# Four taps in one ScalarE operation, one opening load, and new orders for an audio tower on eight cores

**Trace summary.** The page is one execution under the profiler, slowest core; times in us unless marked ns, Lnnn a source line. Parts: engine busy times, 40 slices in busy tenths (PEclk is TensorE's granted clock), DMA queues, the critical chain, the costliest instruction groups (busy, mean ns, idle before and its releaser), DMA issues.

```text
span 129.1 us, 3202 instructions; the slowest of 8 cores (122.8 to 129.1 us)
## 1 busy us (share of the span) xinstructions
PE 107.6 (83%) x1112; PEld 75.6 (59%) x1112; DVE 69.6 (54%) x169; ACT 49.5 (38%) x104; POOL 22.5 (17%) x38
## 2 busy tenths in 40 slices
PE   5649878798599999999599735999479999999970
PEld 5527545576389567887366435578237675655530
DVE  0007697977935206667902562476983648870540
ACT  4003287846452209830530421075063623336200
POOL 7930664803600000020000030011000030000000
PEclk9999999999855699999999996579999999999999
DMA  1999999999200000000000000000000000010001
GB/s 35 255 242 293 309 328 334 317 339 348 117 5 0 0 5 0 5 3 5 0 3 0 5 0 0 0 0 5 0 0 0 0 10 0 0 60 0 3 8 62
DMA packets 2035, 9.99 MB, mean 77 GB/s; under 512 B 224, under 2 KB 608, under 8 KB 1760
## 3 DMA queue, kind: packets, MB, share of 16 engines
q1 hardware_dynamic: 2016, 9.75, 24.0%
HBM read 9.37 MB, written 0.39 MB: 76 GB/s over the span
## 4 chain that ended last, share of the span: by engine, by line
PE 72%; issue 8%; DVE 7%; DMA 5%; ACT 5%; DVEq 0%; SPq 0%; ACTq 0%
PE bank L821 11%; PE bank L1014 9%; PE bank L858 9%; PE bank L989 8%; PE bank L805 8%; DMA c_first<-in_first 5%; PE bank L784 3%; PE bank L970 2%; ACT HT L406 2%; PE bank L898 2%; PE bank L1001 2%; PE bank L918 2%; PE bank L881 2%; PE bank L954 2%; PE bank L934 2%
## 5 line engine op out<-in xcount | busy, mean ns | idle before, releaser
L406 ACT ACTIVATE HT<-bank,c_first 128x368 f32<-128x368 f32 x32 | 16.1, 568 | 12.4 <-PE bank L805 12.3
L821 PE MATMUL bank<-HT,XB 128*64 128x56 f32 (+1 forms) x448 | 17.8, 234 | 1.8 <-issue 1.5
L821 PEld LDWEIGHTS bank<-HT,XB 128*64 128x64 f32 x448 | 15.9, 148 | 4.9 <-issue 4.1
L368 POOL TENSOR_TENSOR ry<-var,minus_half 94x4 f32<-94x4 f32 x4 | 4.0, 1008 | 66.7 <-DVE var L591 66.7
L989 PE MATMUL bank<-Z,c_experts 128*128 128x376 f32 x36 | 13.7, 486 | 1.9 <-DVE Z L644 1.3
L1014 PE MATMUL bank<-mixed,c_experts 128*128 128x376 f32 x36 | 13.6, 481 | 0.0
L487 ACT ACTIVATE hidden<-bank,c_mats 128x376 f32<-128x376 f32 x16 | 9.2, 572 | 10.5 <-PE bank L989 8.3
L747 DVE TENSOR_TENSOR mixed<-hidden,bank 128x376 f32<-128x376 f32 x16 | 8.5, 541 | 7.0 <-ACT hidden L487 3.6
L538 DVE TENSOR_TENSOR VT<-bank,WY 128x368 f32<-128x368 f32 x16 | 8.5, 539 | 6.2 <-PE bank L821 5.7
L858 PE MATMUL bank<-VT,c_mats 128*128 128x368 f32 x32 | 11.8, 526 | 0.0
L989 PEld LDWEIGHTS bank<-Z,c_experts 128*128 128x128 f32 x36 | 6.5, 189 | 6.6 <-issue 4.3
(11 more groups left out here) (126 smaller groups left out, 160.6 us busy)
## 6 DMA issues: line engine op xcount, KB each, us to landing
XB<-in_banded SPq DMA_DIRECT2D x4, 896.0 KB, 12.6
XT<-in_turned SPq DMA_DIRECT2D x4, 736.0 KB, 7.8
c_experts<-in_experts SPq DMA_DIRECT2D x1, 1152.0 KB, 18.3
c_mats<-in_mats SPq DMA_DIRECT2D x1, 1065.0 KB, 11.9
out<-h SPq DMA_DIRECT2D x2, 188.0 KB, 2.3
c_place<-in_place SPq DMA_DIRECT2D x1, 271.5 KB, 7.6
c_first<-in_first SPq DMA_DIRECT2D x1, 130.0 KB, 6.6
```

The lines of the kernel that those rows point to most:

```text
L406: act.activation(HT[z % 2][:, 2 * i:2 * i + 2, :], src, ACT.Abs, bias=cs["row_neg"]).then_inc(bc_read, 1)
L821: mm = pe.matmul(dst, XB[z][:, b, j, :], HT[z % 2][:, KP * h:KP * h + KP, W * b + w0:W * b + w1], start=True, stop=True, skip_group_check= ...
```

**Old kernel.**

- time, median of 3 runs: 132.32 us (131.41 to 132.98)
- profiled execution, its own time: 131.02 us
- its span, slowest core: 129.1 us
- spans of the eight cores: 122.8 to 129.1 us
- granted TensorE clock, mean of a core: 0.919 to 0.972
- busy on the slowest core: TensorE 107.6, VectorE 69.6, ScalarE 49.5, GpSimd 22.5 us
- chain that ended last: TensorE 72%, issue 8%, VectorE 7%, DMA 5%, ScalarE 5%

**Computes.**

```python
off = jnp.einsum('bwkc,ock->bow', xr, w_off) + b_off[None, :, None]
dy = off[:, 0::2]
dx = off[:, 1::2]
...
px = base[None] + dx
x0 = jnp.floor(px)
frac = px - x0
...
wy = jnp.maximum(0.0, 1.0 - jnp.abs(dy))
val = wy[:, None] * ((1.0 - frac)[:, None] * v0 + frac[:, None] * v1)
out = jnp.einsum('bckw,dck->bwd', val, w_def) + b_def
...
h = h + attn(layernorm(h))     # additive tanh estimate + scores, softmax, values
h = h + moe(layernorm(h))      # 8 experts, top 2, one shared expert
```

**Modification.**

- The broadcasts of four taps go to a pair of PSUM banks, two matmuls to each bank, and one ScalarE operation of 736 columns takes them: six `px` steps per quad in place of twelve, on two pairs in place of three banks.
- The small operands of the front and the first quad's input are one array, loaded in two halves ahead of everything else; the first half of the first `conv` waits for the first half only. The selectors are now expanded by VectorE and ScalarE together, and `shares` comes later on ScalarE.
- The order of SyncE's loads is written out like that of the other engines.
- `warm` steps stand between the steps of the attention too: 33 dummies in all, in place of 14.
- The orders of all engines are new. On TensorE `tok1` stands behind `est0.1`, where it stood ahead of `est0.0`; `est0.0` and `est0.1` stand among and behind the last `dense` steps.

```diff
-BCN = PXB + KP // 2
+XG = K // 4
+BCN = XG + KP // 4
...
+OPENING = [("wof", KP * 32), ("boff", 1), ("less_hi", 1), ("less_mid", 1), ("row_neg", 1), ("tapsel", 2 * K), ("selm", 128),
+           ("rowbase", W), ("rowband", W)]
+OPEN = sum(n for _name, n in OPENING)
 PACKS = {
-    "first": [("wof", KP * 32), ("boff", 1), ("less_hi", 1), ("less_mid", 1), ("row_neg", 1)],
-    "place": [("selm", 128), ("rowbase", QT), ("rowband", QT), ("tapsel", 2 * K), ("sharesel", E), ("row_all", BANDS)],
...
-        "warm8 conv0 warm2 place0 warm2 conv1 warm2 place1 px0.0 px0.1 px0.2 px0.3 px0.4 conv2 px0.5 px0.6 px0.7 place2 px0.8 "
-        "px0.9 px0.10 px0.11 dense0.0 px1.0 px1.1 dense0.1 px1.2 px1.3 px1.4 px1.5 px1.6 conv3 px1.7 dense0.2 px1.8 "
-        "dense0.3 px1.9 px1.10 place3 px1.11 dense1.0 px2.0 px2.1 dense1.1 px2.2 px2.3 px2.4 px2.5 px2.6 dense1.2 px2.7 px2.8 "
-        "dense1.3 setup px2.9 px2.10 px2.11 tok0 px3.0 px3.1 px3.2 dense2.0 px3.3 cena0 px3.4 dense2.1 px3.5 px3.6 "
-        "dense2.2 px3.7 px3.8 vara0 px3.9 dense2.3 px3.10 px3.11 dense3.0 hid0 dense3.1 dense3.2 hsc0 spra0 dense3.3 ypart0 "
-        "flg sco0 tok1 est0.0 val0 est0.1 cena1 vara1 hid1 turn0 av0 hsc1 spra1 cenb0 ypart1 varb0 sco1 gate0 est1.0 val1 "
-        "est1.1 sprb0 up0.0 up0.1 up0.2 down0.0 turn1 up0.3 bias0 av1 cb0.0 up0.4 cb0.1 up0.5 cenb1 cb0.2 cb0.3 down0.1 up0.6 "
-        "varb1 gate1 down0.2 cb0.4 up0.7 down0.3 cb0.5 up0.8 down0.4 cb0.6 down0.5 sprb1 cb0.7 down0.6 down0.7 up1.0 up1.1 "
-        "down0.8 up1.2 up1.3 cb1.0 cb1.1 cb1.2 down1.0 up1.4 up1.5 cb1.3 cb1.4 bias1 up1.6 up1.7 down1.1 up1.8 cb1.5 down1.2 "
-        "cb1.6 down1.3 down1.4 cb1.7 down1.5 down1.6 down1.7 down1.8 "
+        "warm1 warm5 warm11 conv0 warm3 place0 warm1 warm1 conv1 place1 px0.0 px0.1 warm2 px0.2 px0.3 px0.4 conv2 px0.5 px1.0 "
+        "dense0.0 dense0.1 place2 px1.1 px1.2 dense0.2 px1.3 conv3 px1.4 px1.5 dense0.3 px2.0 px2.1 place3 setup px2.2 px2.3 "
+        "dense1.0 dense1.1 px2.4 dense1.2 dense1.3 px2.5 px3.0 tok0 px3.1 px3.2 cena0 dense2.0 vara0 dense2.1 hid0 dense2.2 "
+        "px3.3 hsc0 spra0 px3.4 dense2.3 px3.5 ypart0 dense3.0 dense3.1 sco0 est0.0 dense3.2 dense3.3 est0.1 tok1 val0 cena1 "
+        "warm1 turn0 vara1 av0 warm1 hid1 cenb0 hsc1 warm2 spra1 varb0 gate0 warm1 ypart1 warm4 sco1 est1.0 sprb0 est1.1 up0.0 "
+        "up0.1 flg val1 up0.2 up0.3 down0.0 up0.4 turn1 up0.5 cb0.0 cb0.1 cb0.2 av1 cb0.3 cb0.4 bias0 up0.6 cenb1 down0.1 up0.7 "
+        "gate1 cb0.5 varb1 down0.2 down0.3 up0.8 cb0.6 down0.4 down0.5 sprb1 cb0.7 down0.6 down0.7 up1.0 up1.1 down0.8 up1.2 "
+        "cb1.0 cb1.1 up1.3 up1.4 down1.0 cb1.2 up1.5 up1.6 down1.1 cb1.3 up1.7 cb1.4 cb1.5 cb1.6 bias1 down1.2 down1.3 up1.8 "
+        "down1.4 down1.5 cb1.7 down1.6 down1.7 down1.8 "
...
+        pair = [ctx.enter_context(nc.psum_tensor(f"pair{i}", [128, 1024], fp32)) for i in range(4)]
+        bank = [pair[i // 2][:, 512 * (i % 2):512 * (i % 2) + 512] for i in range(8)]
+        BCB, DNB, OFFB, SUMB = (0, 1, 2), (4, 5), 7, 5
         ATT0, ATT1, UPB = (6, 3) * PASSES, (7, 4) * PASSES, (6, 7)
...
-            load_experts()
+            def load_pack(i):
+                pack, arrived = (("mats", mats_in), ("experts", experts_in))[i]
+                sp.dma_start(packs[pack], consts[pack]).then_inc(arrived, 16)
+
+            half = OPEN + KP * QT // 2
+            sp.dma_start(opening_room[:, 0:half], opening[:, 0:half]).then_inc(opening_in, 16)
+            sp.dma_start(opening_room[:, half:], opening[:, half:]).then_inc(rest_in, 16)
+            stages = {"turned": load_turned, "bands": load_bands, "load": load_pack}
+            run(ORDER["sync"], stages)
...
-            act.wait_ge(first_in, 16)
+            act.wait_ge(opening_in, 16)
+            act.activation(pos_sel[:, K // 2:K, :], cs["tapsel"][:, K // 2:K].unsqueeze(2).broadcast_to([128, K // 2, 128]),
+                           ACT.Copy).then_inc(wy_sel_ready, 1)
+            act.activation(wy_sel[:, :, :].rearrange("p q (h c) -> p (q h) c", h=2),
+                           cs["tapsel"][:, K:2 * K].unsqueeze(2).broadcast_to([128, K, C]), ACT.Copy).then_inc(wy_sel_ready, 1)
...
-                src = bank[BCB[n % 3]][:, 0:2 * QT].rearrange("p (t n) -> p t n", t=2)
-                if i < PXB:
+                src = pair[n % 2][:, :].rearrange("p (k c) -> p k c", k=2)[:, :, 0:2 * QT]
+                if i < XG:
                     if i == 0:
                         wait(act, dense_full, QB * (z - 1))
-                    act.activation(HT[z % 2][:, 2 * i:2 * i + 2, :], src, ACT.Abs, bias=cs["row_neg"]).then_inc(bc_read, 1)
+                    dst = HT[z % 2][:, 4 * i:4 * i + 4, :].rearrange("p (k t) n -> p k (t n)", k=2)
+                    act.activation(dst, src, ACT.Abs, bias=cs["row_neg"]).then_inc(bc_read, 1)
...
-                    q = 2 * (i - PXB)
-                    act.activation(WY[z][:, q:q + 2, :], src, ACT.Abs).then_inc(bc_read, 1)
+                    q = 4 * (i - XG)
+                    dst = WY[z][:, q:q + 4, :].rearrange("p (k t) n -> p k (t n)", k=2)
+                    act.activation(dst, src, ACT.Abs).then_inc(bc_read, 1)
...
-            dve.wait_ge(place_in, 16)
-            dve.tensor_copy(pos_sel[:, :, :], cs["tapsel"][:, 0:K].unsqueeze(2).broadcast_to([128, K, 128])).then_inc(
+            dve.wait_ge(opening_in, 16)
+            dve.tensor_copy(pos_sel[:, 0:K // 2, :], cs["tapsel"][:, 0:K // 2].unsqueeze(2).broadcast_to([128, K // 2, 128])).then_inc(
                 pos_sel_ready, 1)
-            dve.tensor_copy(wy_sel[:, :, :].rearrange("p q (h c) -> p (q h) c", h=2),
...
+                    if r and z == 0:
+                        pe.wait_ge(rest_in, 16)
...
-                    pe.wait_ge(wy_sel_ready, 1)
-                wait(pe, bc_read, n - 2)
-                for t in range(2):
-                    sel = pos_sel[:, 2 * i + t, :] if i < PXB else wy_sel[:, 2 * (i - PXB) + t, :]
-                    mm = pe.matmul(bank[BCB[n % 3]][:, QT * t:QT * t + QT], sel, parts3[z % 2][:, :], start=True, stop=True,
+                if i in (XG // 2, XG):
+                    pe.wait_ge(wy_sel_ready, 1 if i < XG else 2)
+                wait(pe, bc_read, n - 1)
+                for t in range(4):
+                    sel = pos_sel[:, 4 * i + t, :] if i < XG else wy_sel[:, 4 * (i - XG) + t, :]
+                    at = 512 * (t // 2) + QT * (t % 2)
+                    mm = pe.matmul(pair[n % 2][:, at:at + QT], sel, parts3[z % 2][:, :], start=True, stop=True,
                                    skip_group_check=True)
                 mm.then_inc(bc_full, 1)
...
-                pe.wait_ge(zeroed, 3)
-                wait(pe, bc_read, gone["px"])
+                if gone["setup"]:
+                    pe.wait_ge(vt_ready, QB * QUADS)
+                else:
+                    pe.wait_ge(zeroed, 3)
+                scratch = bank[SUMB if gone["setup"] else ATT0[0]]
                 for _ in range(n):
-                    pe.matmul(bank[BCB[-1]][:, 0:D], spread[:, :], spread[:, :], start=True, stop=True, skip_group_check=True)
+                    pe.matmul(scratch[:, 0:D], spread[:, :], spread[:, :], start=True, stop=True, skip_group_check=True)
...
```

More of the change, by code:

```diff
@@ L45 @@
 KH = 2 * KQ
+OPENING = [("wof", KP * 32), ("boff", 1), ("less_hi", 1), ("less_mid", 1), ("row_neg", 1), ("tapsel", 2 * K), ("selm", 128),
+           ("rowbase", W), ("rowband", W)]
+OPEN = sum(n for _name, n in OPENING)
 PACKS = {
-    "first": [("wof", KP * 32), ("boff", 1), ("less_hi", 1), ("less_mid", 1), ("row_neg", 1)],
-    "place": [("selm", 128), ("rowbase", QT), ("rowband", QT), ("tapsel", 2 * K), ("sharesel", E), ("row_all", BANDS)],
     "mats": [("ident", RT), ("fold", S), ("own_half", 2 * H), ("wdef", KP * D), ("bdef", 1), ("cls", 1), ("peT", S),
              ("center", 128), ("wq", 128), ("wk", 128), ("wvT", 128), ("w1qT", H), ("w1kT", H), ("b1h", 1), ("gwT", E), ("tri", E * E), ("fb1", 9),
-             ("b2col", 1), ("sb2", 1), ("w2blk", KG * 32), ("b2rows", D)],
+             ("b2col", 1), ("sb2", 1), ("w2blk", KG * 32), ("b2rows", D),
+             ("sharesel", E), ("row_all", BANDS)],
     "experts": [("w1e", 9 * 128), ("w2e", 9 * 128)],
@@ L91 @@
     ),
+    "sync": (
+        "turned1 bands0 turned2 turned3 load0 bands1 bands3 load1 bands2 "
+    ),
 }
-FRONT = {"warm", "conv", "place", "px", "dense", "flg", "setup", "shares", "off", "pos", "hat", "far", "constants", "vt", "dist"}
+FRONT = {"turned", "bands", "load", "warm", "conv", "place", "px", "dense", "flg", "setup", "shares", "off", "pos", "hat", "far", "constants", "vt", "dist"}
 def again(engine, u):
@@ L135, in run, with audio_tower @@
         stages[name](*(int(n) for n in step[len(name):].split(".") if n))
-def audio_tower(nc, turned, banded, consts, out):
+def audio_tower(nc, opening, turned, banded, consts, out):
     fp32, bf16, i32 = mybir.dt.float32, mybir.dt.bfloat16, mybir.dt.int32
@@ L148, in sem @@
```

(86 more changed lines are left out.)

**After the run.** The edit saved 11.5% of the run time.

The changed kernel takes 116.85 us (116.21 to 117.17, four runs) where the kernel before took 132.18 us beside it: a ratio of 0.885, interval 0.879 to 0.891. The comparisons leave out runs in which one die was disturbed; where only one run is left, the text says so and gives the range of all.

What follows compares the result with a forecast made beforehand. TensorE was taken to bound the kernel, at 72% of the chain that ended last. The terms -3.5 - 2.5 - 1 - 0.5 + 1 + 1 = -5.5 gave 126.8 us, 8 times in 10 between 122 and 131.

Steps and rivals of the forecast that it cites:

- TensorE rested in the first unit's softmax: Between second estimate and transposes: the second unit's token matmuls fill TensorE's idle time, about 3.5 us that go.
- The clock was priced at 2.5 us: Right behind the softmax hole: granted clock 0.55 for 6 us; without TensorE's rest about 2.5 us come back.
- The nine dummies in the attention: Behind the second unit's tokens: nine dummies cost up to 2.9 us, mostly in waits; charged as 1 us.
- One load in two halves: Opening: the first convolution waited until 8.14 us for small operands; one load in two halves may bring 1 us.
- The four-tap evictions: ScalarE's 48 evictions become 24 longer ones; worth 0.5 us at most, since ScalarE mostly waited for TensorE there.
- A new wait of 1 us: Second unit's chain, ahead of its experts: it starts later by its tokens and may open a wait, charged 1 us.
- The danger named for the other side: Front: broadcasts on two bank pairs stall behind longer evictions, TensorE rests, the half clock comes there; 134 us.

Runs made afterwards that it cites:

- the new form with the old orders: The changed kernel (four taps per eviction, bank pairs, one opening load) with every engine's orders and the 14 dummies of before, ScalarE's shares step staying late: 127.92 us in one run.

**Why the prediction was wrong.**

The direction was right, and the size wrong: 126.8 us were forecast, 116.85 measured. The main cause of the 15.3 us is on TensorE: the new orders leave it almost no rest from the first tokens on (on the slowest core its idle time up to the first transposes fell from 5.1 to 0.3 us), and the dummies keep its clock at the upper level of 2.4 GHz where rests remain. With only the second unit's token matmuls put back ahead of the tanh estimates the kernel took 125.5 us; with the orders as changed but 14 dummies instead of 33, 124.0 us. The new load and the four-tap evictions bring little beside that: with them, but with the old orders and dummies, the kernel took 127.9 us at best, beside 129.5 and 131.2 us of the kernel before.

Step by step:

- TensorE rested in the first unit's softmax, between the second estimate and the transposes, and the forecast put the second unit's token matmuls there, for 3.5 us. The mechanism was right, and the term too small. Taking the move back costs 6.2 us in the stretch from the first tokens to the transposes, where TensorE's idle time is then 6.3 us in place of 0.3. The forecast counted only the rest behind the second estimate. The old place has a second wait ahead of the tokens, for the last values from VectorE (0.9 us on one core with the move taken back), and the new order puts the estimates there.
- The clock was priced at 2.5 us, in one stretch behind that rest. For that move the size was right: with the tokens back, the stretch from the transposes to the first expert matmul takes 14.8 in place of 12.4 us, at a clock of 0.77 in place of 1.00. But it was counted as the only place. Before the change the slowest core also ran at 0.86 from the first broadcast to the first token matmul, and the opening was slow on all eight cores: the second quad's convolution took 1.27 to 1.46 us on seven of them, after the change 0.83 on each, and on the eighth the first convolution was the slow one.
- The nine dummies in the attention were charged as a cost of 1 us, and the ten further ones in the front were not priced. This is the step that failed: they are a gain. Without the nine the kernel took 121.0 us, 4.1 more, although the rest was filled: on the core whose trace is shown the clock fell to 0.50 in the stretch behind it. With the ten of the front away too it took 124.0 us, 3.0 more. The forecast took it that a TensorE that no longer rests there would keep its clock by itself; it doesn't.
- One load in two halves was priced at 1 us for the opening. The number came true by luck: over the eight cores the median start of the first broadcast went from 14.7 to 13.7 us, but the load didn't do it. With the new load, the old orders and 14 dummies it started at 14.9 us; with the front's dummies raised to 24 in that same kernel, at 13.9. The forecast had the cause wrong here: this 1 us came with the dummies.
- The four-tap evictions were priced at half a microsecond at most. Cut back into two operations each, the kernel took 117.2 us, 0.35 more and within the spread. The argument was right, that ScalarE waits for TensorE there. But nothing else was priced in the stretch from the first broadcast to the first tokens, and over the eight cores its median fell from 24.4 to 21.5 us. With the new load and evictions under the old orders it was 23.6 us, so most of the gain there needs the new orders and the dummies.
- A new wait of 1 us for the second unit ahead of its experts was charged, and did not come. The stretch from the first expert matmul to TensorE's last one is 1.1 us longer, but TensorE is busy for 33.09 of its 33.10 us: it holds work that stood earlier before.
- The danger named for the other side, broadcasts that stall on two bank pairs, did not show as a rest that lowers the clock: from the first broadcast to the first token matmul TensorE's idle time fell from 4.2 to 3.4 us on the slowest core.

The differences from the changed kernel (8.7 us for the tokens' place, 7.1 for 19 dummies, 0.35 for the evictions) needn't sum to 15.3, since the tokens' place and the dummies work on the same clock. How much of the front's gain is the loads' order and how much the broadcasts' order was not tried apart.

The Trainium skill, "TensorE: Matmul & The Clock Gate", section "Part 1: The HAM clock gate", says that the lower clock is the default state and that activity lifts it. The traces agree: with the nine dummies in the attention, whose results nobody reads, one core was granted 1.00 from the transposes to the first expert matmul, and without them its clock fell to 0.50.

**What to carry to other kernels.**

Where the critical engine has two clock levels, price a rest twice: the time itself, and the slower work behind it, which here was 6.2 and 2.4 us for one hole. Ask of each wait on that engine what other ready work could stand there, at both ends of the block that is moved; where there is none, dummies in the wait can be worth more than they cost. When operations of an engine become fewer or longer, lay out the orders anew: the new form with the old orders gained 2.4 us at best, and less than 1 us on the median core, of 15.3. And when a term of a forecast comes true, check its cause: the opening's 1 us was priced for the load and came with the dummies.

**What the runs showed that was not expected.**

- The clock fell without a long rest. With the nine dummies of the attention taken out, core 1's TensorE records show 7.86 us busy in the 8 us up to the transposes and 5.75 of 6.53 behind them, with single waits of 0.35 and 0.42 us, and the clock was 0.73 in that stretch and 0.50 in the next.
- Cores with the same program differ: in the changed kernel seven cores took 12.4 us from the first transposes to the first expert matmul, and the slowest 13.94 at a clock of 0.88. As the time is that of the slowest core, a clock that falls only now and then still costs. Before, the spans of the cores reached from 122.8 to 129.1 us, after from 111.8 to 115.1.
- More dummies are not always better: with the new form and the old orders, adding the front's dummies and twenty around the softmax made the stretch from the first broadcast to the first token matmul slower on core 0, 26.56 in place of 23.46 us, and in the median of the cores, 26.4 in place of 23.6. Why the clock fell there (0.87) stays open.
